# A decoder layer for sixteen sequences on one core: the step loop written out, and the last operation of each layer norm moved from VectorE to ScalarE

**Profile.** The page is one execution under the profiler, slowest core; times in us unless marked ns, Lnnn a source line. Parts: engine busy times, 40 slices in busy tenths (PEclk is TensorE's granted clock), DMA queues, the critical chain, the costliest instruction groups (busy, mean ns, idle before and its releaser), DMA issues.

```text
span 1221.7 us, 26940 instructions
## 1 busy us (share of the span) xinstructions
PE 1103.5 (90%) x8452; PEld 899.4 (74%) x8452; DVE 1026.8 (84%) x3175; ACT 805.0 (66%) x1982; POOL 460.8 (38%) x710
## 2 busy tenths in 40 slices
PE   2667789999998999989998999989998999999797
PEld 1445677787887887878877887777777878777686
DVE  0199999999999899979999899979999899999510
ACT  1244578686877768676877768667877668685642
POOL 2022234434352525334352534425252433534233
PEclk8757799999998999999999999989999899999798
DMA  3043000010101000010101001010101001000000
GB/s 109 9 156 156 12 5 26 5 29 5 29 2 32 4 17 18 7 30 5 29 2 31 6 8 26 5 31 1 31 3 30 6 6 29 5 5 5 1 5 4
DMA packets 23712, 28.33 MB, mean 23 GB/s; under 512 B 14488, under 2 KB 20352, under 8 KB 23296
## 3 DMA queue, kind: packets, MB, share of 16 engines
q1 hardware_dynamic: 22240, 16.63, 5.2%
q10 hardware_dynamic: 1312, 9.73, 2.0%
HBM read 20.83 MB, written 1.84 MB: 19 GB/s over the span
## 4 chain that ended last, share of the span: by engine, by line
PE 61%; ACT 11%; DVE 10%; issue 7%; ACTq 0%; DVEq 0%; POOLq 0%; POOL 0%
PE y_ps L847 18%; PE g L775 11%; PE z_ps L775 8%; PE t_ps L833 6%; PE s_ps L775 6%; PE z_ps L859 5%; DVE topn L657 3%; DVE left L665 3%; ACT hid L472 2%; PE g L817 2%; ACT L591 2%; ACT L588 2%; ACT e_all L436 1%; DVE left L661 1%; ACT kT L492 1%
## 5 line engine op out<-in xcount | busy, mean ns | idle before, releaser
L665 DVE MATCH_REPLACE8 left<-topn,left 128x375 f32<-128x375 f32 x672 | 353.3, 533 | 0.0
L657 DVE MAX8 topn<-left 128x8 f32<-128x375 f32 x672 | 344.5, 540 | 3.8
L340 POOL TENSOR_TENSOR e_all<-e_all,e_left 128x375 f32<-128x375 f32 x224 | 216.4, 987 | 104.7 <-ACT e_left L428 103.0
L847 PE MATMUL y_ps<-ew_s,hid 128*112 128x256 f32 x1024 | 238.5, 382 | 0.0
L847 PEld LDWEIGHTS y_ps<-ew_s,hid 128*112 128x112 f32 x1024 | 175.7, 178 | 39.3 <-issue 5.2
L411 ACT ACTIVATE pT<-t_ps 125x384 f32<-125x384 f32 x224 | 112.8, 504 | 125.8 <-PE t_ps L833 124.3
L333 POOL TENSOR_TENSOR nmax<-top,minus_one 128x2 f32<-128x2 f32 x112 | 21.3, 190 | 394.5 <-DVE top L651 394.2
L651 DVE MAX8 top<-s_ps 128x8 f32<-128x375 f32 x224 | 114.4, 547 | 55.3 <-PE s_ps L775 52.6
L359 POOL TENSOR_TENSOR hid<-hid,gate_bc 128x448 f32<-128x448 f32 x128 | 141.2, 1136 | 27.5 <-ACT gate_bc L411 27.5
L833 PEld LDWEIGHTS t_ps<-ident,e_all 128*125 128x125 f32 x672 | 98.4, 193 | 71.2 <-issue 62.3
L833 PE MATMUL t_ps<-ident,e_all 128*125 128x128 f32 x672 | 125.1, 296 | 18.3 <-ACT pT L411 17.1
(11 more groups left out here) (128 smaller groups left out, 1513.5 us busy)
## 6 DMA issues: line engine op xcount, KB each, us to landing
ew_s<-in_ew ACTq DMA_DIRECT2D x2, 4096.0 KB
ctxT_s<-in_ctxT SPq DMA_DIRECT2D x16, 375.0 KB, 3.2
qd_self<-qk_s SPq DMA_DIRECT2D x128, 14.0 KB, 1.8
qd<-attT SPq DMA_DIRECT2D x128, 14.0 KB, 1.8
x<-in_x SPq DMA_DIRECT2D x16, 112.0 KB, 2.1
x0T<-in_xT SPq DMA_DIRECT2D x16, 112.0 KB, 2.1
out_x<-xo SPq DMA_DIRECT2D x16, 112.0 KB, 1.9
wqkv_s<-in_wqkv SPq DMA_DIRECT2D x1, 768.0 KB, 5.0
```

The lines of the kernel that those rows point to most:

```text
L340: nc.gpsimd.tensor_tensor(e_all[p][:, j, :], e_all[p][:, j, :], e_left[:, j, :], ALU.subtract)\
L657: found[j] = step(nc.vector.max(topn[:, j, :], left[p][:, j, :]))
L665: ins = nc.vector.match_replace(left[p][:, j, :], topn[:, j, :], left[p][:, j, :], LOWEST)
L847: last = nc.tensor.matmul(y_ps[0:T, 0:D], hid[:, e, c, :], ew2_s[:, e, c, :], start=False, stop=(e == NE - 1 and c == HC - 1))
```

**Old kernel.**

| what | before |
|---|---|
| median of 3 runs (lowest to highest) | 1223.68 us (1221.58 to 1225.14) |
| the profiled execution's own time | 1223.47 us |
| its span in the profile | 1221.7 us |
| TensorE matmul busy | 1103.5 us (90%) |
| TensorE weight load busy | 899.4 us (74%) |
| VectorE busy | 1026.8 us (84%) |
| ScalarE busy | 805.0 us (66%) |
| GpSimd busy | 460.8 us (38%) |
| chain that ended last | PE 61%, ACT 11%, DVE 10%, issue 7% of the span |

**Reference program.**

```python
x = layernorm(x + self_attention(x))           # 16 heads of 16, window of 128 (all 112 tokens)
x = layernorm(x + cross_attention(x, ctx))     # 16 heads, 375 keys, only the 32 largest scores of each row kept
x = layernorm(x + moe(x))                      # 8 experts 256 -> 512 -> 256, 2 largest of 8 gate logits; moe(x) contains x itself

def layernorm(x, eps=1e-5):
    m, v = mean(x, -1), var(x, -1)
    return (x - m) / sqrt(v + eps)

# cross attention, per head
scores = Q @ K.T / 4                           # 112 x 375
w = softmax(top_k(scores, 32))                 # the other 343 weights are zero
context = w @ V[selected]
```

**Modification.** All 19 steps are written out, so there is no hardware loop and every semaphore value is a constant. The last operation of each layer norm becomes one ScalarE activation, `Identity` with a scale of `rstd` and a bias of `-mean * rstd`. GpSimd computes the bias with two more operations of one column, a negation of the mean and a product. On ScalarE the activation stands behind `exp_all` of pair 3 (second layer norm) and of pair 5 (third, then first), ahead of the evacuations of that pair.

```diff
@@ steps
     fixed = lambda n: Seq(0, n, n % 2) if 0 <= n < NB else None
-    for n in range(-1, FIRST):
-        iteration(fixed(n + 1), fixed(n), fixed(n - 1), fixed(n - 2))
-    with eng.Fori(FIRST, NB - 2, 2) as i:
-        for j in range(2):
-            seq = lambda d: Seq(i, j + d, (1 + j + d) % 2)
-            iteration(seq(1), seq(0), seq(-1), seq(-2))
-    for n in range(NB - 1, NB + 2):
+    for n in range(-1, NB + 2):
         iteration(fixed(n + 1), fixed(n), fixed(n - 1), fixed(n - 2))
@@ buffers
-        ln_ve = [sb(f"ln_ve{n}", [T, 1]) for n in range(3)]
-        ln_rs = [sb(f"ln_rs{n}", [T, 1]) for n in range(3)]
+        ln_cols = sb("ln_cols", [T, 12])
+        ln_ve, ln_rs, ln_nm, ln_nb = ([ln_cols[:, 4 * n + k:4 * n + k + 1] for n in range(3)] for k in range(4))
@@ GpSimd, rstd
                 nc.gpsimd.tensor_tensor(ln_ve[n][:, :], ln_mv[n][:, 1:2], eps_col[:, :], ALU.add).then_inc(var_ready[n], 1)
-                pool.wait_ge(var_ready[n], seq.at(1, 1))
+                nc.gpsimd.tensor_tensor(ln_nm[n][:, :], ln_mv[n][:, 0:1], minus_one[0:T, 0:1], ALU.mult).then_inc(var_ready[n], 1)
+                pool.wait_ge(var_ready[n], seq.at(2, 2))
                 nc.gpsimd.tensor_tensor(ln_rs[n][:, :], ln_ve[n][:, :], minus_half[:, :], ALU.pow)\
                     .then_inc(rstd_ready[n], 1)
+                pool.wait_ge(rstd_ready[n], seq.at(1, 1))
+                nc.gpsimd.tensor_tensor(ln_nb[n][:, :], ln_nm[n][:, :], ln_rs[n][:, :], ALU.mult).then_inc(shift_ready[n], 1)
@@ ScalarE
+            def layernorm(n, seq, r, ready):
+                act.wait_ge(shift_ready[n], seq.at(1, 1))
+                nc.scalar.activation(r[:, :], r[:, :], ACT.Identity, bias=ln_nb[n][:, :], scale=ln_rs[n][:, :])\
+                    .then_inc(ready, 1)
...
+                    if s == 3 and C:
+                        layernorm(1, C, x2[C.par], x2_ready)
                     if s == 3 and A:
                         for g in range(4):
                             self_probs_out(A, g)
...
                     if s == 5:
-                        if A:
+                        if D_:
+                            layernorm(2, D_, xo, xo_ready)
+                        if A:
+                            layernorm(0, A, x1, x1_ready)
                             keys_out(A, 0)
                             keys_out(A, 1)
@@ VectorE
-                value = value if isinstance(value, int) else dve.to_reg(value)
...
-            def layernorm(n, seq, r, ready):
-                dve.wait_ge(rstd_ready[n], seq.at(1, 1))
-                nc.vector.tensor_scalar(r[:, :], r[:, :], ln_mv[n][:, 0:1], ln_rs[n][:, :], ALU.subtract, ALU.mult)\
-                    .then_inc(ready, 1)
...
-                        if at == (3, 2) and C:
-                            layernorm(1, C, x2[C.par], x2_ready)
...
-                        if at == (4, 2) and D_:
-                            layernorm(2, D_, xo, xo_ready)
-                        if at == (5, 0) and A:
-                            layernorm(0, A, x1, x1_ready)
```

More of the change, by code:

```diff
@@ L42 @@
 Y_USES = ["logits", "wT", "wbcA", "wbcB", "y"]
-FIRST = 3
 def rows_of(t):
@@ L210, in decoder_kernel @@
         rstd_ready = [sem(f"rstd_ready{n}") for n in range(3)]
+        shift_ready = [sem(f"shift_ready{n}") for n in range(3)]
         lg_top_ready, lg_nmax_ready = sem("lg_top_ready"), sem("lg_nmax_ready")
```

**Outcome.** Run time went up by 1.0%.

| what | before | after |
|---|---|---|
| median (lowest to highest), 7 runs each | 1225.14 us (1221.58 to 1232.94) | 1238.04 us (1235.92 to 1243.67) |
| ratio, 95% interval | | 1.0101 [1.0065, 1.0137] |
| the profiled execution's own time, its span | 1223.47 us, 1221.7 us | 1235.92 us, 1234.1 us |
| VectorE, ScalarE, GpSimd busy | 1026.8, 805.0, 460.8 us | 1014.0, 826.6, 477.1 us |

A forecast was written before the change was run, and what follows sets the result against it. The prediction took TensorE and VectorE, both nearly full, to bound the steady part, with waits at the loop's edges on top. Its sum was 1223.7 - 30.5 - 5 - 1, about 1187 us, range 1176 to 1196 us.

The forecast's parts named there:

- That the loop's edges cost 5 x 6.1 = 30.5 us, and go: At the five back edges of the loop: a step across one takes 6.1 us more; writing out saves 30.5 us.
- the slow clock behind them: On TensorE after the 3.50 us issue wait at a loop edge: sixteen matmuls take 3.75 us, slowed by a fallen clock.
- the forecast's case for slower: Instruction fetch without a loop: engines stand at every step, 43 us more, about 1266 us; chance of slower 0.03.
- That these 30.5 us all reach the time: The edges lie wholly on the chain, so losing them takes the kernel to 1193.2 us.
- That the moved operation relieves VectorE and brings 5 us: Layer norms taken off VectorE: 1.2 us per step, 19 us in all, of which a quarter to a third counts, 5 us.
- That the only counterweight is two activations before the keys, 0.8 us per step: On ScalarE: two activations precede the evacuations of the keys, for which TensorE waits, some 0.8 us later per step.
- That constants in place of register values save 1 us: Semaphore waits throughout the kernel: waiting on constants in place of registers may save a little, counted as 1 us.

**Why the prediction was wrong.**

The main cause: ScalarE works in order, and in pair 3 the new activation of the second layer norm stands ahead of the evacuations for which TensorE waits. It can't start until GpSimd has its bias column, so ScalarE stands 2.48 us, and with the activation's own 0.60 us the evacuations come 3.1 us later relative to the work before them. TensorE then stands 1.74 us for them in each step, where it didn't stand before, and the steps get 2.0 us longer by it. With that activation put behind the four evacuations and nothing else moved, a step took 67.2 us in place of 69.25 us, and the kernel took 1208.93 us, 0.9862 of before, where the whole change took 1.0101 of before. With the activation in its place and GpSimd's column made 0.7 us earlier, the step got 0.69 us shorter.

**That the loop's edges cost 5 x 6.1 = 30.5 us, and go.** Right as a mechanism and in size for the steady stretch. With the steps written out alone, twelve steps took 799.1 us in place of 829.1 us, 66.6 us each. TensorE's five waits of 3.3 us with nothing to wait for are gone, and the slow clock behind them, which the forecast had named: sixteen matmuls behind such a wait took 3.75 us at a granted clock of 0.50 (1.2 GHz), and the same sixteen took 1.94 us at 1.00 (2.4 GHz) in the step before. The Trainium skill, "Runtime: NRT & Kernel Launch", section "Instruction fetch mechanics", says that a taken branch out of the pages already fetched makes the engine wait for the target page, while straight code is fetched ahead. By that rule, the trace agrees, with such waits of TensorE at the five back edges alone and none in 19 written-out steps. So the forecast's case for slower, a stand of 6.1 us at every step, didn't come about.

**That these 30.5 us all reach the time.** Too high. Written out alone, the kernel took 1204.40 us against 1222.72 us, 18.3 us less. In the profiled executions the fill before the steady stretch was 4.0 us longer and the end behind it 5.2 us longer. Most of that went with a lower clock: the first step of the end took 64.8 us, with a granted clock of 0.64 in its first 9.6 us, where it had taken 61.8 us, with 1.00 there; the step before the last took 46.6 us at a mean of 0.87, where it had taken 43.8 us at 0.96, with the same matmuls. The whole change took 45.9 us at 0.91 for that last one. Written-out code alone doesn't decide it: written out, but with the second layer norm's operation back on VectorE, it took 43.8 us at 0.96, and with the loop kept and all three operations moved 45.8 us at 0.92. As each kernel has one traced execution, it stays open whether the clock there differs by kernel or by execution.

**That the moved operation relieves VectorE and brings 5 us.** Wrong in sign, and the step that failed. VectorE's busy time did fall, from 1026.8 to 1014.0 us, by 12.8 us where 19 us had been counted, and ScalarE's rose by 21.6 us. But VectorE's waits for the scores, which TensorE computes, rose from 52.6 to 84.9 us, before and then after (total us, times, longest us):

```profile
DVE top L651 <- PE s_ps L775: 52.6, 44, 11.1
```

```profile
DVE top L655 <- PE s_ps L768: 84.9, 59, 12.9
```

What VectorE was spared, it stood waiting for TensorE. Even with the stand in pair 3 removed and all three operations still on ScalarE, a step took 67.2 us, not less than the 66.6 us with all three on VectorE. In the same twelve steps the move costs 31.9 us in written-out code (831.0 against 799.1 us) and 31.5 us in the loop (860.6 against 829.1 us).

**That the only counterweight is two activations before the keys, 0.8 us per step.** Right in place and close in size: with those two on ScalarE and the operation of pair 3 back on VectorE, a step took 0.7 us more than with all three on VectorE. That this 0.7 us comes from those two alone isn't shown, as GpSimd's additional columns stayed in that kernel. But it wasn't a counterweight, as no gain showed on the other side; and the sum had no term for the activation in pair 3, which at 2.0 us per step was three times as dear. This omission is the larger part of the failed step. The change lists it, and the trace of before could have priced it. There, GpSimd's power, the operation that the new column needs, ended at 631.31 us, and ScalarE began the evacuations at 629.16 us:

```profile
629.81 0.72 POOL L383 TENSOR_TENSOR x<-x,bproj_s 112x256 f32<-112x256 f32 x1
630.49 0.19 POOL L325 TENSOR_TENSOR ln_ve<-ln_mv,eps_col 112x1 f32<-112x1 f32 x1
630.76 0.55 POOL L327 TENSOR_TENSOR ln_rs<-ln_ve,minus_half 112x1 f32<-112x1 f32 x1
```

These are GpSimd's operations in pair 3 before the change, start and length in us. An activation put ahead of the evacuations had to wait 631.31 - 629.16 = 2.2 us at least, without the two GpSimd operations that the change adds, and its own 0.60 us comes on top. On VectorE, the same operation had stood two rounds further on, at 633.13 us, 1.8 us after the column was ready: that slot hid the wait.

**That constants in place of register values save 1 us.** Not seen: a step off the edges takes 66.6 us in both forms, and no row had given this term a price.

Put together for the steady stretch: -30.0 us for the edges, + 24.2 us for the stand in pair 3 (831.0 - 806.8), + 7.7 us for the rest of the move (806.8 - 799.1), together + 1.9 us. The profiled span of the whole change grew by 12.4 us: these 1.9 us, 5.6 us ahead of the stretch, where the steps of the fill have the same stand, and 4.9 us behind it, 3.3 us of them in the last step, at a granted clock of 0.77 where it had been 0.86.

**What to carry to other kernels.**

An operation that moves to an engine with idle time brings its wait with it, and in an in-order queue the wait falls on all that stands behind. So before busy times are compared, read from the trace when the operation's last input is ready and when the engine's next instruction starts today. The difference, with the operation's own time, is how much later all behind it comes: at least 2.2 + 0.6 us by the trace before, and 3.1 us in the kernel. What of that is paid depends on how closely a nearly full engine waits for it: here 2.0 us in each step. Place it behind the urgent work, or where its input has long been there, and judge the two parts of a double change apart, since here one of -30 us and one of +32 us looked like almost nothing.

**What the runs showed of the hardware that was not expected.**

- A back edge of the hardware loop cost 6.0 us of this kernel's time, (829.1 - 799.1) / 5, while VectorE's own wait at the head of the step was 2.2 us and TensorE's 3.3 us. Most of the rest is the clock. At the edge at 665 us TensorE stood 3.50 us; the granted clock was 0.50 from 668.3 to 672.0 us, sixteen matmuls took 3.75 us in place of 1.94 us, and the next sixteen 2.54 us in place of 1.95 us. Over the twelve steps, the same 6336 matmuls kept TensorE busy 797.8 us with the loop and 782.9 us written out, 3.0 us less for each edge.
- With the same 330 matmuls in each, the last step but one took 43.8 us at a granted clock of 0.96 (the kernel before), 45.9 us at 0.91 (the whole change) and 46.6 us at 0.87 (the steps written out alone). The parts outside the steady stretch differ between profiled kernels by enough to hide steady work from a comparison of whole times: between the kernel that is only written out and the one that also has the first and third layer norm's operation on ScalarE they differ by 9.9 us, against 8.5 us the other way in the twelve steady steps.
